# A hybrid layer on eight cores: the last layer of the first tokens as 16 columns of the first half's second layer, the third attention round for the own batch alone, and the convolution taps as one row

**Trace summary.** The page is one execution under the profiler, slowest core; times in us unless marked ns, Lnnn a source line. Parts: engine busy times, 40 slices in busy tenths (PEclk is TensorE's granted clock), DMA queues, the critical chain, the costliest instruction groups (busy, mean ns, idle before and its releaser), DMA issues. The chain is left out here.

```text
span 227.2 us, 3179 instructions; the slowest of 8 cores (204.6 to 227.2 us)
## 1 busy us (share of the span) xinstructions
PE 194.8 (86%) x1047; PEld 161.2 (71%) x1047; DVE 142.8 (63%) x322; ACT 148.3 (65%) x298; POOL 69.1 (30%) x50
## 2 busy tenths in 40 slices
PE   7399897995699498769979999998899999899980
PEld 7388776683578354369659758895888879899980
DVE  0203579969999799797996766447653775624200
ACT  3502979699455978732892365978996698896320
POOL 1005933003797479405584540070000000000000
PEclk9999887699557887965695699999969859999965
DMA  5697000000000000000000000000000000000010
GB/s 94 221 350 245 4 0 0 1 4 0 0 0 0 0 0 0 0 4 0 1 1 3 0 0 0 0 3 1 0 3 0 0 4 0 0 3 0 1 49 13
DMA packets 2119, 5.73 MB, mean 25 GB/s; under 512 B 370, under 2 KB 1010, under 8 KB 1970
## 3 DMA queue, kind: packets, MB, share of 16 engines
q1 hardware_dynamic: 1954, 5.44, 7.6%
q10 hardware_dynamic: 144, 0.03, 0.1%
HBM read 5.18 MB, written 0.29 MB: 24 GB/s over the span
## 5 line engine op out<-in xcount | busy, mean ns | idle before, releaser
L508 POOL TENSOR_TENSOR U<-U,cs 128x1024 f32<-128x1024 f32 x16 | 38.2, 2386 | 37.8 <-DVE carried L938 23.7
L584 ACT ACT_TABLE_LOAD x36 | 46.2, 1283 | 0.6
L1216 PE MATMUL PS<-U,M 128*128 128x512 f32 x48 | 28.7, 727 | 0.9 <-DVE front L968 0.9
L1216 PE MATMUL PS<-front_rounded,pick 96*128 96x256 f32 x64 | 20.6, 417 | 9.5 <-ACT cs L689 5.1
L1216 PE MATMUL PS<-one_role_rounded,WH 128*128 128x64 f32 x160 | 26.1, 317 | 2.9 <-DVE one_role_rounded L1017 2.1
L1216 PEld LDWEIGHTS PS<-one_role_rounded,WH 128*128 128x128 f32 x160 | 24.9, 236 | 4.9 <-DVE one_role_rounded L1017 2.3
L679 ACT ACTIVATE A<-front,a_neg 128x256 f32<-128x256 f32 x64 | 27.0, 497 | 2.0 <-DVE U L933 2.0
L1216 PE MATMUL PS<-fb,WH 128*128 128x256 f32 x160 | 24.9, 309 | 1.0 <-DVE fb L1017 0.8
L1216 PE MATMUL PS<-fa,WH 128*128 128x256 f32 x160 | 25.3, 304 | 0.1
L1216 PEld LDWEIGHTS PS<-front_rounded,pick 96*128 96x128 f32 x64 | 13.3, 246 | 16.5 <-issue 16.0
L1216 PEld LDWEIGHTS PS<-fb,WH 128*128 128x128 f32 x160 | 22.1, 211 | 2.4 <-DVE fb L1017 1.2
(11 more groups left out here) (186 smaller groups left out, 317.8 us busy)
## 6 DMA issues: line engine op xcount, KB each, us to landing
U<-fmats SPq DMA_DIRECT2D x4, 640.0 KB, 11.8
M<-mats SPq DMA_DIRECT2D x1, 1064.0 KB, 7.8
WC<-taps SPq DMA_DIRECT2D x1, 512.0 KB, 3.5
x_extra<-extra SPq DMA_DIRECT2D x1, 256.0 KB, 2.8
x_own<-own SPq DMA_DIRECT2D x1, 256.0 KB, 3.8
outT<-EP SPq DMA_DIRECT2D x2, 128.0 KB, 1.8
w_in<-w_x SPq DMA_DIRECT2D x1, 128.0 KB, 4.1
t_rep<-rep SPq DMA_DIRECT2D x1, 128.0 KB, 13.7
```

Of the source, the lines that this page charges most:

```text
L508: ended(pool.tensor_tensor(u, u, c, ALU.mult), h)
L584: act.preload_act_table_set({"ln": "natural_log_exp_and_others", "silu": "silu_and_others", "gelu": "gelu_and_others"}[name])
L1216: return te.matmul(out, w, x, start=start, stop=stop, **kw)
```

**Timings so far.**

| | us |
|---|---|
| median of 3 runs | 228.98 (226.6, 228.98, 229.25) |
| the profiled execution's own time | 228.97 |
| span in its trace, slowest core (core 6) | 227.2 |

**Computes.**

```python
x = x + mamba(layernorm(x))          # W_in, conv of 4 taps, silu, scan over time with 16 states, * silu(z), W_out
x = x + ffn(layernorm(x))
x = x + attention(layernorm(x))      # changes tokens 0 to 15 of a batch; every other token gets the bias ob alone
x = x + ffn(layernorm(x))

def ffn(x):                          # ternary weights, width 512
    h = silu(w1 x * s1) * (w2 x * s2)
    h = gelu(h1 h * sh1)
    h = gelu(h2 h * sh2)
    return w3 h * s3

for it in range(3):                  # attention: rounds over 16 tokens, 16 heads of 8
    iter_out = softmax(ln(q @ lqw) . kn * scale) @ vi
    diff = mean(abs(iter_out - prev))    # over all 4 batches
    brk = diff < 0.01 + 0.1 * diff and it > 0 and not done
    attn_out = attn_out if done else iter_out
    ...
```

**Patch.** The strip's order of batches becomes own batch first. Once the attention has ended, `xatt` writes its 16 columns of the own batch straight into columns 0 to 15 of half A's `x2`, and `A.fres0` writes the other 240; the second FFN of half A then yields the final result for them, the FFN pass on 64 columns and the second output are gone, and in the first role the second layer of half A (`A.fm1`) waits for `T.xatt`. The third round of the attention runs on 16 columns in place of 64. The first role's second layer of half A takes four PSUM banks for its inner products (`A_WIDE`), as the second role did in both layers. The taps arrive as one row of 1024 values and a product with a column of ones spreads them over the partitions into PSUM (`C.taps`), which the multiplication by w_in reads. The transfers are reordered: the own tokens and the part of the matrices that the front reads are issued ahead of the wait for all engines' arrival, the rest of the matrices behind the FFN weights. The written orders of all engines in both roles are new, and `outT` is stored half B first.

```diff
-MATS = [("ident", P), ("w_z", DI), ("w3", MT * D), ("w_xproj", DT * 104), ("w_out", DT * D), ("w_dt", DI), ("qw", D), ("kw", D), ("vw", D),
+MATS = [("ident", P), ("w_z", DI), ("w_xproj", DT * 104), ("w_dt", DI), ("w_out", DT * D), ("w3", MT * D), ("qw", D), ("kw", D), ("vw", D),
...
-A.vp3 B.C7 A.vp2 A.gp2 T.vo B.sum4 B.sum5 T.ci B.sum6 T.vi B.sum7 A.h0 T.k T.v B.out A.h3 T.q A.h2 T.vv T.kk B.fm0 T.ck B.fv0
-T.vk A.hh0 T.vit T.qq0 T.rep T.cq0 A.hh3 A.hh2 T.vq0 B.gp0 B.vp0 A.dn0 B.vp1 T.logit0 B.gp1 A.fm1 B.vp3 B.gp3 B.gp2 B.vp2 A.fv1
-B.h0 B.h3 T.pt0 B.h2 T.att0 A.vp4 A.vp5 A.gp5 T.qq1 A.gp4 T.cq1 T.vq1 B.hh0 B.hh2 B.hh3 T.logit1 B.dn0 A.vp6 A.gp7 B.fm1 A.vp7
-A.gp6 T.pt1 B.fv1 T.att1 B.gp5 B.vp5 T.qq2 B.vp4 B.gp4 T.cq2 T.vq2 B.gp6 B.gp7 B.vp7 B.vp6 T.logit2 A.h4 B.h4 B.h6 T.pt2 B.h7
-T.diff T.att2 A.h6 A.h7 T.ow T.fm0 T.fv0 B.hh4 B.hh7 B.hh6 T.vp1 T.vp0 T.gp0 T.gp1 A.hh4 T.vp3 T.gp3 T.gp2 T.vp2 B.dn1 T.h0
-A.hh6 T.h3 A.hh7 T.h2 A.dn1 T.hh0 T.hh2 T.hh3 T.dn0
...
+B.B4 S.h2 A.out B.sum1 B.sum2 B.C4 B.B5 B.sum3 B.C5 S.hh0 B.B6 A.fm0 S.hh2 B.C6 S.hh3 B.B7 S.dn0 B.sum4 T.co A.fv0 B.C7 T.vo
+B.sum5 T.ci T.vi B.sum6 T.q T.v T.k A.gp1 A.vp1 B.sum7 T.kk T.vv A.gp0 A.vp0 A.vp3 A.gp3 T.ck B.out T.vk B.fm0 T.vit A.gp2 T.qq0
+B.fv0 T.cq0 T.rep T.vq0 B.gp0 B.gp1 A.vp2 B.vp1 B.vp0 T.logit0 B.gp2 B.vp2 B.gp3 A.h0 T.pt0 B.vp3 T.att0 T.qq1 T.cq1 A.h3 T.vq1
+B.h0 A.h2 B.h2 B.h3 T.logit1 A.hh0 B.hh0 B.hh2 B.hh3 T.pt1 A.hh3 T.att1 A.hh2 T.qq2 T.cq2 B.dn0 T.vq2 B.fm1 T.logit2 B.fv1 A.dn0
+T.pt2 T.att2 T.diff B.gp4 B.vp4 B.vp5 B.gp5 T.ow B.vp6 B.gp6 B.vp7 B.gp7 A.fm1 A.fv1 B.h4 B.h7 B.h6 A.vp4 A.gp4 A.vp5 A.gp5
+B.hh4 B.hh6 A.gp7 A.vp7 A.gp6 A.vp6 B.hh7 A.h4 A.h6 A.h7 B.dn1 A.hh4 A.hh7 A.hh6 A.dn1
...
-        FFN["T"] = FFN["S"]
-
-        FFN_SECOND = FFN | {"A": Ffn(memory_a, (6, 7), (4, 5))}
+        A_WIDE = Ffn(memory_a, (6, 7), (4, 5))
+
+        def ffn_first(q, f):
+
+            return A_WIDE if q == "A" and f == 1 else FFN[q]
+
+        def ffn_second(q, f):
+            return A_WIDE if q == "A" else FFN[q]
 
...
+        ROUNDS = 3
+
+        def q_width(n):
+
+            return EFF if n == f"q{ROUNDS - 1}" else NT
+
+        def batches(t):
+            return 1 if t == ROUNDS - 1 else NB
...
             sp.dma_start(role_sb[:, :], role).then_inc(role_in, 16)
             sp.dma_start(M[:, 0:P], mats[:, 0:P]).then_inc(ident_in, 16)
+            sp.dma_start(taps_row, taps).then_inc(taps_in, 16)
             sp.dma_start(x_extra[:, :], extra).then_inc(extra_in, 16)
             sp.dma_start(C[:, :], cols).then_inc(cols_in, 16)
             sp.dma_start(w_in[:, :], w_x).then_inc(wx_in, 16)
+            sp.dma_start(x_own[:, :], own).then_inc(own_in, 16)
+            sp.dma_start(M[:, P:FRONT_MATS], mats[:, P:FRONT_MATS]).then_inc(mats_in, 16)
             sp.wait_ge(arrived, 4)
-            sp.dma_start(WC[:, :, :].rearrange("p k n -> p (k n)"), taps).then_inc(taps_in, 16)
-            sp.dma_start(x_own[:, :], own).then_inc(own_in, 16)
-            sp.dma_start(M[:, P:], mats[:, P:]).then_inc(mats_in, 16)
             for k in range(WPARTS):
                 sp.dma_start(staged[:, k * WPART:(k + 1) * WPART], fmats[:, k * WPART:(k + 1) * WPART]).then_inc(w_in_parts[k], 16)
+            sp.dma_start(M[:, FRONT_MATS:], mats[:, FRONT_MATS:]).then_inc(rest_in, 16)
             sp.dma_start(t_rep[0:NT, :], rep).then_inc(rep_in, 16)
-            for k, h in enumerate(("A", "B")):
+            for k, h in ((1, "B"), (0, "A")):
                 sp.wait_ge(*ROLES[0].V.after(h + ".fres1"))
                 sp.dma_start(outT[:, k * N2:(k + 1) * N2], FFN[h].x3[:, :]).then_inc(stored, 16)
             sp.wait_ge(stored, 16 * HALVES)
@@ -469,12 +484,12 @@
...
-                act.wait_ge(*ROLES[0].V.after("T.fres0"))
-                act.dma_start(specT, FFN["T"].x3[:, :]).then_inc(spec_stored, 16)
-                act.wait_ge(spec_stored, 16)
...
-                    dve.wait_ge(taps_in, 16)
+                    dve.wait_ge(*E.after("C.taps"))
                     dve.wait_ge(wx_in, 16)
-                    ended(dve.tensor_tensor(WC[:, :, :], WC[:, :, :], w_in[:, :].unsqueeze(1).broadcast_to([P, DC, DI]), ALU.mult), "C")
+                    wide = PS[:, 1:3, :].rearrange("p a (k n) -> p (a k) n", n=DI)
+                    ended(dve.tensor_tensor(WC[:, :, :], wide, w_in[:, :].unsqueeze(1).broadcast_to([P, DC, DI]), ALU.mult), "C")
...
-                    if q in MIX and q != "S" and f == 0:
+                    if q == "S":
+                        src, dst = F.x1, F.x2
+                    elif f == 0:
                         dve.wait_ge(*G.after(f"{q}.ob"))
                         src, dst = F.x1o, F.x2
-                    elif q == "S":
-                        src, dst = F.x1, F.x2
                     else:
-                        src, dst = (F.x1 if q == "T" else F.x2), F.x3
-                    ended(dve.scalar_tensor_tensor(dst[:, :], F.inner[0], col("s3"), src[:, :], ALU.mult, ALU.add), q)
+                        src, dst = F.x2, F.x3
+                    lo = EFF if R.first and q == "A" and f == 0 else 0
+                    ended(dve.scalar_tensor_tensor(dst[:, lo:], F.inner[0][:, lo:], col("s3"), src[:, lo:], ALU.mult, ALU.add), q)
...
                     pe(f"logit{t}")
-                    step(dve.reduce_max(smax, lg, AX.X))
+                    r = 32 * batches(t)
+                    step(dve.reduce_max(smax[0:r], lg[0:r], AX.X))
...
-                    step(dve.scalar_tensor_tensor(FFN["T"].x1[:, :], p_q[:, 0:NT], col("ob"), spec, ALU.add, ALU.add))
+                    step(dve.scalar_tensor_tensor(FFN("A", 1).x2[:, 0:EFF], p_q[:, 0:EFF], col("ob"), spec[:, 0:EFF], ALU.add, ALU.add))
...
+                def taps_(_, k):
+
+                    te.wait_ge(taps_in, 16)
+                    te.wait_ge(*G.after("C.one"))
+                    for half in range(2):
+                        last = mm(bank(1 + half), one_col[0:1, 0:1].broadcast_to([1, P]), taps_row[0:1, half * H:(half + 1) * H])
+                    ended(last, "C")
...
                     def fm(q, f):
-                        F = FFN[q]
-                        te.wait_ge(*V.after(f"{q}.fres0" if f else "T.xatt" if q == "T" else f"{q}.res"))
+                        F = FFN(q, f)
+                        te.wait_ge(*V.after(f"{q}.fres0" if f else f"{q}.res"))
+                        if R.first and q == "A" and f == 1:
+                            te.wait_ge(*V.after("T.xatt"))
...
-                        for b in range(NB):
+                        for b in range(batches(t)):
...
-    spec = np.zeros((D, H), np.float32)
-    spec[:, 0:NT] = x[:, 0:EFF].transpose(2, 0, 1).reshape(D, NT)
     maps = []
     for core in range(NCORES):
         b, second = core // 2, core % 2
+        spec = np.zeros((D, H), np.float32)
+        spec[:, 0:NT] = x[(b + np.arange(NB)) % NB, 0:EFF].transpose(2, 0, 1).reshape(D, NT)
```

More of the change, by code:

```diff
@@ L50 @@
 WPART = NFMAT // WPARTS
-COMMON = {"pe": "", "act": "", "dve": "C.cent C.pick", "pool": "C.mean C.eps C.one"}
+FRONT_MATS = MAT_AT["w_dt"][1]
+COMMON = {"pe": "", "act": "", "dve": "C.cent", "pool": "C.mean C.eps C.one"}
 FIRST = {
     "pe": """
-S.cent S.var C.warm4 S.px0 S.px1 C.warm2 M.cent S.pz1 S.pz0 C.warm6 S.xp C.warm1 S.dt0 S.dt1 C.warm4 M.var S.C M.px1 M.px0 M.pz1
-M.pz0 M.xp S.B M.dt0 M.dt1 N.px0 N.px1 N.pz1 N.pz0 N.xp A.B0 A.C0 S.sum A.B1 A.C1 N.dt1 N.dt0 A.B2 A.C2 S.out A.B3 A.C3 S.fm0
@@ L69 @@
-A.hh6 T.h3 A.hh7 T.h2 A.dn1 T.hh0 T.hh2 T.hh3 T.dn0
+S.cent S.var C.taps C.warm4 M.cent S.px1 S.px0 S.pz1 S.pz0 S.xp M.var S.dt1 S.dt0 S.B M.px0 M.px1 M.pz1 C.warm2 M.pz0 C.warm6
+M.xp C.warm1 C.warm4 M.dt0 M.dt1 S.C N.px1 N.px0 N.pz1 N.pz0 A.B0 A.C0 S.sum A.B1 A.C1 A.B2 A.C2 S.out N.xp A.B3 A.C3 N.dt0 A.B4
+A.sum0 A.C4 A.sum1 A.B5 S.fm0 N.dt1 S.fv0 C.count A.C5 C.warm107 A.B6 A.C6 S.gp1 S.vp0 S.vp1 S.gp0 A.sum2 A.B7 A.sum3 A.sum4
+A.C7 S.vp3 B.B0 A.sum5 B.C0 C.warm104 S.vp2 B.B1 S.gp2 B.C1 A.sum6 S.gp3 C.warm102 B.B2 A.sum7 B.C2 B.sum0 S.h0 B.B3 B.C3 S.h3
@@ L75 @@
[L75 to L78, removed]
@@ L83 @@
+A.gg4 A.gg5 A.gg7 A.gg6
 """,
     "dve": """
[L85 to L88, removed]
@@ L93 @@
[L93 to L96, removed]
@@ L97 @@
-B.fres1 T.ll2 T.ll1 T.ll0 T.ll3 A.fres1 T.fres0
+C.pick
+C.aneg C.conv S.norm C.wh0 S.bdr S.bhi S.blo C.wh1 C.wh2 S.re0 S.re1 M.norm S.dl S.dx S.sd0 C.wh3 S.sd1 S.su1 S.su0 M.bdr M.bhi
+M.blo S.ss0 S.ss1 M.dl S.sg0 S.sg1 M.dx A.u0 C.some A.scan0 S.y1 A.keep0 A.u1 S.y0 A.scan1 S.yz A.u2 A.keep1 A.scan2 N.bdr A.u3
+A.keep2 S.res A.scan3 N.bhi A.u4 N.blo A.keep3 A.scan4 S.fn0 A.u5 A.keep4 S.fh0 A.scan5 S.fx0 C.known A.u6 A.keep5 N.dl A.scan6
+S.mu1 A.u7 A.keep6 N.dx A.scan7 S.mu0 B.u0 S.hi1 A.keep7 B.scan0 S.hi0 S.lo1 B.u1 S.mu2 B.scan1 S.lo0 S.hi2 B.u2 A.y1 S.mu3 A.y0
@@ L98 @@
+T.sub1 B.ll1 B.ll2 B.ll3 T.sm1 T.rc1 T.prb1 T.ptc1 T.atc1 T.qc1 T.df1 T.qz2 B.fres0 T.nq2 T.mx2 T.sub2 T.sm2 T.rc2 T.prb2 B.fn1
```

(41 more changed lines are left out.)

136 lines of the change are left out of this document (77 added, 59 removed).

**Forecast.** Even cores bound by TensorE in their last third: 227.2 - 16.6 (TensorE work) - 2 (end) - 3 (start) = 205.6 us for core 6. With the slowest of eight cores and 1.8 us from span to time: 209 us, range 203 to 215.

**After the run.** The kernel now needs 8.5% less time.

| | median us | runs |
|---|---|---|
| before | 227.96 | 10 (225.7 to 229.25) |
| after | 212.38 | 10 (206.63 to 213.91) |

The ratio is 0.915, with a 95% interval of 0.906 to 0.924: 8.5% faster. The ratio compares only executions in the faster of two states that the chip shows (206.63 to 209.18 us in the changed kernel); the medians of the table, over all executions, have the ratio 0.932. The time is inside the range of 203 to 215, 3.4 us above the 209 that was named. The profiled execution took 213.57 us, with a span of 212.0 us on its slowest core.

What follows compares the result with a forecast made beforehand.

Steps and rivals of the forecast that it cites:

- the even cores set the time: Whole kernel: even cores' spans of 218.1 and 227.2 us limit, against 204.6 and 210.7 of the odd ones.
- TensorE binds their last third: Last third of the even cores: TensorE work taken out counts, 16.6 us in all, with idle time at the two ends.
- the size of the pass: Strip's second FFN: removing it frees 13.1 us of TensorE products, plus an estimated 2 for norm and down product.
- 2 of waiting: Last 27 us of core 6: of 6.2 us TensorE idle, 2 come back as two wide halves overlap.
- the start: Strip's input projection on even cores: waits until 11.45 us for the taps; one row and earlier matrices gain 3 us.
- The third round: Attention's third round: sixteen small products of 1.94 us become four, 1.5 us less TensorE.
- The step that failed on the odd cores: Start of the odd cores: only the wait goes, 3 or 4 us, core 7 to about 207, limiting like the even ones.
- The rival, that the attention's residual stays near 195 us,: Three rounds as latency chain: xatt near 195 us, half A's pass ends at 228 or more, time 230; slower given 0.01.
- The step that it would come ten or more us earlier: Attention's residual, at 196.7 us before: comes ten or more us earlier, since second layers' work now stands behind it.
- the slowest of eight cores and the way from span to time: End of the sum: slowest of eight near-equal cores, and 1.8 us from span to time, lead to 209 us.

**Why the prediction was right on the time, and which of its steps missed.**

**The main cause: the FFN pass on the 64 columns is gone from a TensorE-bound stretch.** The prediction said that the even cores set the time, that TensorE binds their last third, and that this pass is most of the gain. The whole change took the even cores' least span from 218.0 to 203.2 us. With the pass alone left out of the kernel before, it fell from 218.0 to 204.2 us and the time from 228.7 to 217.0; core 2 fell by 13.4 us (218.5 to 205.1), all of it behind the last scan. The windows of that core in the kernel before and in the one without the pass show what this was made of (PE, PEld, DVE, ACT, POOL busy):

```profile
sum 219.00, PE 184.00 PEld 151.11 DVE 142.64 ACT 148.38 POOL 68.84; mean PE 46.00 PEld 37.78 DVE 35.66 ACT 37.09 POOL 17.21
```

```profile
sum 206.00, PE 172.30 PEld 139.37 DVE 139.06 ACT 138.22 POOL 68.78; mean PE 43.08 PEld 34.84 DVE 34.76 ACT 34.56 POOL 17.19
```

11.7 us of TensorE work went (184.0 to 172.3), and 1.7 us of waiting. The waiting is at the very end: from the last residual to the end it was 5.1 us, and 3.3 without the pass. Between two kernels that both have the changed start (the taps as one row, the early transfers), that end stayed at 5.8 and 5.7 us, and leaving out the pass gave 11.7 us (core 0, from the last scan on: 96.7 and 85.0). So the pass is worth its TensorE work, 11.7 us, and the 2 us of waiting on top hold in one of the two comparisons.

**The term that was too large: the size of the pass.** The prediction had 15.1 us for the pass with its norm and down product, and 2 of waiting: 17.1 in place of 11.7 to 13.4. It took half of the 26.1 us that both passes' products held on the slowest core. But the two passes do not cost the same there: with the second one left out, the first one's 80 products held 15.5 us on core 6 (10.9 on core 2), so the second's held 10.6 (10.5 on core 2: 21.4 us for both), and not 13.1.

**The step that failed on the even cores: the start.** The prediction gave them 3 us because one row of taps arrives early, and took the product that spreads the row for free. But that product takes TensorE 2.0 to 3.8 us right before the taps can be used, and with the changed start put alone into the kernel before the strip's projection started at 11.5 and 12.0 us (cores 6 and 2), where it had started at 11.1 to 11.6: the even cores did not move (median 220.5 and 220.8 us). In the changed kernel the new order also puts the centring of the own tokens (1.9 us) ahead of the projection, which starts at 12.1 to 15.0 us. The even cores gained only where TensorE's order was changed too, with the own half's variance and projection moved up: the own projection then starts at 19.0 and 21.9 us (cores 4 and 2), not at 26.1, and on these cores the scans start at 42 to 45 us in place of 46.7 and end at 116.4 to 119.3 in place of 122.4, 3 to 6 us earlier. With the new orders and the transfers of before the first scan is at 46.8 again (core 0). The 3 us came true in size, by a cause that was not named.

**What gave part of it back: the new written order behind the last scan.** The prediction's sum had nothing for this. On core 2 it takes from the last scan to the end of the last residual 91.0 us in the kernel before, 79.3 with the pass left out, and 82.2 in the changed kernel, although that one also has the narrower third round, worth 1 to 3 us. So against leaving the 16 columns out, the changed kernel pays 4 to 6 us for its order, in which half A's second layer stands last. It is no TensorE work and not the wait. This is core 2 from near its last scan to the last residual, cut where the attention's residual lands; the changed kernel first, then the kernel before with the pass left out:

```profile
120.00:140.00 20.00, 16.65 (x84) 11.55 (x83) 11.16 (x37) 11.64 (x25) 7.43 (x5) 0.91 0.00 0
140.00:176.00 36.00, 33.07 (x236) 29.68 (x236) 19.21 (x64) 25.72 (x51) 0.00 (x0) 0.95 0.00 1
176.00:202.00 26.00, 23.70 (x170) 21.66 (x169) 12.61 (x36) 18.56 (x37) 0.00 (x0) 0.94 0.03 8
```

```profile
123.00:143.00 20.00, 19.51 (x122) 15.25 (x121) 11.51 (x35) 14.18 (x30) 4.99 (x3) 1.00 0.00 1
143.00:189.00 46.00, 43.04 (x297) 37.82 (x295) 27.19 (x87) 38.46 (x72) 2.33 (x3) 0.89 0.00 1
189.00:202.00 13.00, 11.53 (x80) 10.44 (x80) 3.05 (x8) 4.12 (x10) 0.00 (x0) 1.00 0.02 5
```

TensorE is busy for 73.4 and 74.1 us, nearly the same, but idle for 8.6 and 4.9. Most of the difference is in the first 20 us, 3.4 us idle against 0.5: there the attention's queries, keys and values are prepared, and the first FFN layers of the halves are what TensorE has besides. Over the rest up to the attention's residual, in which its rounds run, the idle time is the same in both (2.9 and 3.0 us). With half A's wait for the attention taken away, the orders kept, the stretch behind the last scan stayed at 87.6 us (core 4, with and without the wait): the in-order queue already holds A back. Which part of the new order costs the time was not tried by itself, so that it is half A's late place and not another of its moves is not shown.

**The third round** was put at 1.5 us; put back to 64 columns it cost 1.1 to 3.4 us behind the last scan, on three of four cores nearly 3. It is right in kind, and on most cores it was worth nearly twice the forecast.

**The step that failed on the odd cores.** They were to gain 3 to 4 us and to limit the time beside the even ones. They gained 10.4 (210.1 to 199.7 us) and limit nothing: none was above 203.4 us in the changed kernel. The early transfers with the old orders gave 7.0 of it: the projection of the prefix went from 22.25 to 16.70 us (core 1). What had held it was the own tokens, not the taps alone. This is TensorE on core 1 of the kernel before:

```profile
16.51 2.08 PE L1216 MATMUL PS<-x_own,cent_w 128*128 128x512 f32 x2 [6.60 <-DMA x_own<-own]
...
22.25 7.06 PE L1216 MATMUL PS<-one_role,WC 128*128 128x512 f32 x16
```

The centring of the own tokens stands in TensorE's order ahead of the prefix's variance, and waited 6.6 us for them; the taps were multiplied in by 16.4 us and then waited for TensorE. Both transfers were issued at 9.9 and 10.3 us only, behind the wait for every engine's arrival, which on the even cores ended at 6.4 to 6.7; the prediction priced the odd cores as the even ones. Without the early transfers the new orders leave the odd cores at 208.9 us. Their gain still counted: had the odd cores stayed at 209, their median would stand above the even cores' 206.4, as it does where the old transfers are kept (208.9 and 208.6 with the new orders, 209.6 and 207.4 with the pass alone left out).

**The rival, that the attention's residual stays near 195 us,** fell: it came at 178.9 us on core 6 where it had come at 196.7. The step that it would come ten or more us earlier was right in size, but the order, which was its reason, gave only 8.6 of the 17.8 us; the rest is the earlier scans. On core 2 it is 12.8 us (188.63 to 175.88), 9.7 of them behind the last scan.

**Where luck came in.** The prediction took 21.6 us off the slowest even core, from 227.2 to 205.6 us, and added 3.4 for the slowest of eight cores and the way from span to time. Like for like, the even cores fell by less: the least span by 14.8 us (218.0 to 203.2), the median by 14.1 (220.5 to 206.4), the slowest core of the two profiles by 15.2 (227.2 to 212.0). So the sum was 6 us too large, by the pass and by what the new order gave back. That the even cores' median of 206.4 us is near the 205.6 is chance, since the one was worked out for the slowest core and the other is a median. The time fell by 15.6 us where 20 were forecast, and the range was wide enough for that.

**What to carry to other kernels.**

A pass on few columns costs TensorE nearly as much as one on many: on core 2 of the kernel before, 160 products of 64 columns kept it busy for 21.4 us and 160 of 256 columns for 24.9. Where the columns can travel in another pass, the narrow pass can be removed at no other cost than its order; look then at what the dependency does to the order behind it, since here the in-order queue, and not the wait itself, kept the layer late. An earlier transfer is worth only what the engine's written order can use: try the transfer and the order together, and each alone, and look at each role of the program by itself. When a sum starts from one core, compare it with the same core, or with the same rank among the cores, afterwards.

**What the runs showed of the hardware.**

The same products at the start of an even core take two very different times, and what follows is later by as much. The changed kernel, core 0 and then core 4:

```profile
7.33 3.78 PE L1244 MATMUL PS<-WC,one_col 1*128 1x512 f32 x4
...
19.79 2.02 PE L1244 MATMUL PS<-front,mean_w 128*128 128x512 f32 x2
```

```profile
6.85 1.98 PE L1244 MATMUL PS<-WC,one_col 1*128 1x512 f32 x4
...
15.30 1.08 PE L1244 MATMUL PS<-front,mean_w 128*128 128x512 f32 x2
```

3.78 against 1.98 us, and 2.02 against 1.08; the strip's sixteen projections between them took 3.51 against 2.09. On core 0 the first scan is at 49.6 us and the last at 123.9, on core 4 at 42.0 and 116.4; behind the last scan both take about 88 us. The 8 us between the two spans (212.0 and 204.0) are thus nearly all there at the first scan (7.6), and 5.4 of them when the products above have run (21.81 and 16.38 us). Core 0's TensorE has no gap in which to make up for it (busy for 4.00 us of every 4 from 8 to 20 us). A spread of this size is not new: in the kernel before the even cores differ by 8.7 us (227.2 and 218.5), but there only 3.3 of it are present at the first scan (50.0 and 46.7), and 8.4 at the last (130.8 and 122.4). The granted clock of these stretches does not show it; core 0, then core 4 (behind POOL's busy time stand the granted clock, the DMA share and GB/s):

```profile
8.00:12.00 4.00, 4.00 (x8) 1.63 (x7) 0.85 (x1) 1.33 (x2) 0.00 (x0) 1.00 0.97 373
```

```profile
8.00:12.00 4.00, 4.00 (x12) 2.29 (x11) 1.82 (x3) 0.86 (x1) 0.00 (x0) 0.63 0.96 375
```

The slow core has 1.00 in the record and the fast one 0.63, the other way round than their durations. The ratio of the durations, 1.7 to 1.9, is near that of the two levels, 2.4 and 1.2 GHz; that the clock is the cause is read from this ratio and was not tried. The Trainium skill, page "TensorE: Matmul & The Clock Gate", section "Seeing it yourself", warns that the clock records have been observed to be unreliable; these rows agree with it, if the durations do go by the clock. In the opening of this kernel the durations of like products are the better sign of the clock.
